# A second, channel-major load of x with its deviations sent through DRAM as a row, and rank products in single passes

**Trace summary.** One profiled execution on the slowest core, in us unless ns is written; L12 is line 12 of the kernel. 1 busy time (PEld: TensorE's weight loads), 2 busy tenths in 40 slices (PEclk: granted clock), 3 DMA queues, 4 the chain that ended last, 5 costly groups with the idle time before them and its releaser, 6 DMA issues.

```text
span 1975.2 us, 36825 instructions
## 1 busy us (share of the span) xinstructions
PE 1879.0 (95%) x8981; PEld 1312.4 (66%) x8981; DVE 1487.6 (75%) x6675; ACT 1600.4 (81%) x3068; POOL 1361.5 (69%) x1094
## 2 busy tenths in 40 slices
PE   3999999999999999997499999999999999999996
PEld 2666666666666666664377777777777777777774
DVE  5687787778777877776377777777777777777775
ACT  3787878787878788775298999998999998999995
POOL 2267666766776676667467777777777777777775
PEclk9999999999999999999599999999999999999998
DMA  6022222222222222111566666766666666666662
GB/s 181 25 66 68 67 70 67 68 66 68 71 66 66 67 72 67 59 50 50 193 202 207 201 209 209 213 207 207 202 208 210 213 208 205 203 211 211 213 207 76
DMA packets 121094, 272.93 MB, mean 138 GB/s; under 512 B 26084, under 2 KB 34685, under 8 KB 120882
## 3 DMA queue, kind: packets, MB, share of 16 engines
q1 hardware_dynamic: 85680, 209.91, 35.2%
q0 software_dynamic: 32000, 58.87, 8.6%
q10 hardware_dynamic: 3202, 1.80, 0.4%
HBM read 204.47 MB, written 66.98 MB: 137 GB/s over the span
## 4 chain that ended last, share of the span: by engine, by line
PE 91%; ACT 2%; issue 2%; POOL 2%; DVE 1%; DMA 1%; ACTq 0%; SPq 0%; POOLq 0%; DVEq 0%
PE y_ps L994 13%; PE mix_ps L1113 7%; PE mix_ps L1114 7%; PE mix_ps L1115 7%; PE mix_ps L1026 5%; PE turn_ps L973 4%; PE mix_ps L1013 4%; PE mix_ps L1020 4%; PE turn_ps L1099 4%; PE up_ps L1099 4%; PE turn_ps L1100 4%; PE turn_ps L1101 4%; PE up_ps L1100 4%; PE up_ps L1101 4%; PE tok_ps L1122 3%; PE up_ps L986 3%
## 5 line engine op out<-in xcount | busy, mean ns | idle before, releaser
L458 POOL DMA_INDIRECT out<-out_sb,idx x412 | 425.6, 1033 | 267.8 <-DVE out_sb L918 159.0
L874 DVE TENSOR_TENSOR g_lo<-g,g_hi 128x512 fp32r<-128x512 f32 x618 | 424.2, 687 | 201.4 <-ACT g_hi L588 201.1
L431 POOL DMA_INDIRECT sorted_rows<-rows,pos x392 | 382.4, 976 | 119.0 <-issue 104.2
L588 ACT CAST g_hi<-g 128x512 fp32r<-128x512 f32 x618 | 380.7, 616 | 13.1
L447 POOL TENSOR_TENSOR ex<-euler,rows 128x16 f32<-128x16 f32 x103 | 305.1, 2962 | 10.0 <-DMA rows<-sorted_rows 9.6
L994 PE MATMUL y_ps<-g,d_mlp 128*100 128x512 f32 x588 | 295.5, 597 | 9.1 <-ACT y_sb L535 8.5
L1113 PE MATMUL mix_ps<-g_hi,ew 128*96 128x512 f32 x618 | 244.8, 396 | 0.3 <-DVE g_lo L874 0.2
L1114 PE MATMUL mix_ps<-g_hi,ew 128*96 128x512 f32 x618 | 244.5, 396 | 0.0
L1115 PE MATMUL mix_ps<-g_lo,ew 128*96 128x512 f32 x618 | 244.3, 395 | 0.0
L526 ACT ACTIVATE g<-up_ps 128x512 f32<-128x512 f32 x294 | 172.8, 605 | 68.3 <-PE up_ps L987 67.8
L985 PE MATMUL up_ps<-y_hi,w_hi 98*128 98x512 f32 x294 | 214.4, 729 | 1.8 <-DVE y_lo L793 1.8
(11 more groups left out here) (177 smaller groups left out, 4173.5 us busy)
## 6 DMA issues: line engine op xcount, KB each, us to landing
ew<-expert_w SPq DMA_DIRECT2D x206, 384.0 KB, 4.1
ew<-expert_w SPq DMA_DIRECT2D x206, 288.5 KB, 3.6
rows<-sorted_rows SPq DMA_DIRECT2D x103, 394.0 KB
x_in<-in_x SPq DMA_DIRECT2D x49, 384.0 KB, 3.1
out<-out_sb,idx POOLq DMA_INDIRECT x412
sorted_rows<-rows,pos POOLq DMA_INDIRECT x392, 2.5
sorted_rows<-pad_rows SPq DMA_DIRECT2D x11, 394.0 KB, 4.9
expert_w<-w_hi SPq DMA_DIRECT2D x4, 192.0 KB, 2.4
```

The source lines that it names most:

```text
L431: pool.indirect_dma_start(out=sorted_rows[:, :], out_offset=bass.IndirectOffsetOnAxis(ap=pos[:, r, s:s + 1], axis=0), in_=rows[:, r, s, :] ...
L458: pool.indirect_dma_start(out=out_rows, out_offset=bass.IndirectOffsetOnAxis(ap=idx[:, r, s:s + 1], axis=0), in_=out_sb[:, r, s, :], in_of ...
L588: act.copy(g_hi[:, n % PART_RING, :], g[:, n % G_RING, :]).then_inc(hi_done, 1)
L874: dve.tensor_tensor(g_lo[:, n % PART_RING, :], g[:, n % G_RING, :], f(g_hi[:, n % PART_RING, :]), ALU.subtract).then_inc(lo_done, 1)
```

**Timings so far.**

| what | value |
|---|---|
| median of 3 runs | 1977.77 us (1976.39 to 1978.71) |
| profiled execution, own time | 1976.94 us |
| its span | 1975.2 us |
| 90 to 900 us (phase 1, 810 us): busy PE / DVE / ACT / POOL | 802.19 / 638.02 / 645.63 / 562.79 us |
| the same stretch: granted TensorE clock, DMA share, GB/s | 1.00, 0.20, 66 |
| 970 to 1975 us (phase 2, 1005 us): busy PE / DVE / ACT / POOL | 985.41 / 768.12 / 886.69 / 727.57 us |

**Task.**

```python
x = x + _L0_conv_ref(_ln_c(x), ...)       # _ln_c: (v - mean) / sqrt(var + 1e-6) over 96 channels
t = _to_tokens(x)
t = t + _L0_ffn_ref(_ln_t(t), ...)

def _L0_conv_ref(x, A, Bm, Cm, ...):
    w = windows(x)                         # (windows, 49, 96)
    w = _ln(w, ln1_w, ln1_b)
    xB = w @ Bm
    for each of the 49 steps: h = xB[step] + h @ A; out[step] = h @ Cm
    xr = back from windows(out)
    y = _ln(xr, ln2_w, ln2_b)
    y = gelu(y @ W1 + b1) @ W2 + b2        # 96 -> 384 -> 96
    return xr + y

def _L0_ffn_ref(x, ...):
    probs = softmax(x @ gate_w + gate_b)
    masked = probs kept for the top 2, divided by their sum
    y[e] = gelu(x @ w1[e] + b1[e]) @ w2[e] + b2[e]    # 96 -> 384 -> 96, 4 experts
    return sum over e of masked[e] * y[e]
```

**Change tried.** x is loaded a second time with channels on partitions (x_chan, laid out on the host as the tokens of the tile, subtile by subtile). The reciprocal deviations of a tile (rstd), one per token, are written to DRAM as a row of 1,024 and read back to all 96 channel partitions; VectorE multiplies the two into x_t. Subtracting the mean is moved into the weights: each column of the scaled Bm has its mean taken away once, at the start. The normalisation of x on ScalarE, its transposes on TensorE and its copy from PSUM leave the kernel. The VectorE half of the normalisation of rows moves to ScalarE. The rank products take fp32r operands, and down(p, 3) stands behind up(p, 5).

```diff
+            def load_x_t(t):
+                if t >= XT_RING:
+                    sp.wait_ge(x_t_ok, t - XT_RING + 1)
+                sp.dma_start(x_raw_t[:, t % XT_RING, :], x_chan[t, :, :]).then_inc(x_t_loaded[t % XT_RING], 16)
+
+            def turn_rstd(t):
+
+                sp.wait_ge(rstd_xt_ok, t + 1)
+                sp.dma_start(rstd_rows[t, :].rearrange("(p s) -> p s", s=SUBS), rstd_xt[:, t % 2, 0, :]).then_inc(rstd_saved, 16)
+                if t >= 1:
+                    sp.wait_ge(x_t_ok, t)
+                sp.wait_ge(rstd_saved, 16 * (t + 1))
+                sp.dma_start(rstd_t[:, :], rstd_rows[t:t + 1, :].to_broadcast([C, TOK])).then_inc(rstd_t_loaded, 16)
...
-            for t in range(X_RING):
+            for t in range(XT_RING):
                 load_x(t)
+                load_x_t(t)
+            for t in range(XT_RING, X_RING):
+                load_x(t)
+                if t - XT_RING < XT_RING:
+                    turn_rstd(t - XT_RING)
...
-            for t in range(X_RING, TILES):
-                load_x(t)
+            for t in range(XT_RING, TILES):
+                load_x_t(t)
+                if t + X_RING - XT_RING < TILES:
+                    load_x(t + X_RING - XT_RING)
+                turn_rstd(t)
...
-                    pool.wait_ge(x_n_ok, t - 1)
+                    pool.wait_ge(rstd_saved, 16 * (t - 1))
...
-            def normalise_x(t, part):
-                if part == 0:
-                    act.wait_ge(shift_x_ok, t + 1)
-                    if t >= 2:
-                        act.wait_ge(x_turned, t - 1)
-                for s in range(part * HALF_SUBS, (part + 1) * HALF_SUBS):
-                    ins = act.activation(x_n[:, t % 2, s, :], x_in[:, t % X_RING, s, :], ACT.Identity,
-                                         scale=rstd_xt[:, t % 2, 0, s:s + 1], bias=shift_x[:, t % 2, s:s + 1])
-                if part == 1:
-                    ins.then_inc(x_n_ok, 1)
...
             def normalise_rows(t):
                 act.wait_ge(shift_t_ok, t + 1)
-                for s in range(HALF_SUBS, SUBS):
+                for s in range(SUBS):
                     ins = act.activation(rows[:, t % ROW_RING, s, COL_T:COL_ID], rows[:, t % ROW_RING, s, COL_X2:COL_BELOW], ACT.Identity,
-                                         scale=rstd_xt[:, t % 2, 1, s:s + 1], bias=shift_t[:, s - HALF_SUBS:s - HALF_SUBS + 1])
+                                         scale=rstd_xt[:, t % 2, 1, s:s + 1], bias=shift_t[:, s:s + 1])
                 ins.then_inc(t_n_ok, 1)
...
-                if tile(p + 2):
-                    normalise_x(p + 2, 0)
...
-                if tile(p + 2):
-                    normalise_x(p + 2, 1)
...
-                    act.wait_ge(x_turned, p + 3)
-                    if p + 2 >= 1:
-                        act.wait_ge(h_summed, p + 2)
-                    act.copy(x_t[0:C, :], turn_ps[0:C, :]).then_inc(x_t_ok, 1)
...
+                dve.scalar_tensor_tensor(b_aug[0:C, 0:C], in0=mix_ps[0:C, EXPERTS:CG], scalar=-1.0 / C, in1=b_sc[:, :],
+                                         op0=ALU.mult, op1=ALU.add)
...
-            def shift_of_x(t):
-                if t >= 2:
-                    dve.wait_ge(x_n_ok, t - 1)
-                dve.scalar_tensor_tensor(shift_x[:, t % 2, :], in0=moment[:, LN_X, :, 0], scalar=-1.0, in1=rstd_xt[:, t % 2, 0, :],
-                                         op0=ALU.mult, op1=ALU.mult).then_inc(shift_x_ok, 1)
+            def deviation_of_x(t):
                 dve.tensor_tensor(dev_x[:, t % DEV_RING, :], var_eps[:, LN_X, :], rstd_xt[:, t % 2, 0, :], ALU.mult).then_inc(dev_ok, 1)
 
             def shift_of_rows(t):
                 if t >= 1:
                     dve.wait_ge(t_n_ok, t)
-                dve.scalar_tensor_tensor(shift_t[:, :], in0=moment[:, LN_T, HALF_SUBS:, 0], scalar=-1.0,
-                                         in1=rstd_xt[:, t % 2, 1, HALF_SUBS:], op0=ALU.mult, op1=ALU.mult).then_inc(shift_t_ok, 1)
-
-            def normalise_rows(t):
-                for s in range(HALF_SUBS):
-                    ins = dve.tensor_scalar(rows[:, t % ROW_RING, s, COL_T:COL_ID], rows[:, t % ROW_RING, s, COL_X2:COL_BELOW],
-                                            moment[:, LN_T, s, 0:1], rstd_xt[:, t % 2, 1, s:s + 1], ALU.subtract, ALU.mult)
+                dve.scalar_tensor_tensor(shift_t[:, :], in0=moment[:, LN_T, :, 0], scalar=-1.0,
+                                         in1=rstd_xt[:, t % 2, 1, :], op0=ALU.mult, op1=ALU.mult).then_inc(shift_t_ok, 1)
+
+            def scale_x(t):
+                i = t % XT_RING
+                dve.wait_ge(x_t_loaded[i], 16 * (t // XT_RING + 1))
+                dve.wait_ge(rstd_t_loaded, 16 * (t + 1))
+                if t >= 1:
+                    dve.wait_ge(h_summed, t)
+                dve.tensor_tensor(x_t[0:C, :].rearrange("c (s p) -> c s p", s=SUBS), x_raw_t[:, i, :].rearrange("c (s p) -> c s p", s=SUBS),
+                                  rstd_t[:, :].rearrange("c (p s) -> c s p", s=SUBS), ALU.mult).then_inc(x_t_ok, 1)
...
+                dve.wait_ge(score_counted, t + 1)
+                dve.tensor_copy(count_r[:, :], count[:, :, SUBS - 1]).then_inc(count_ok, 1)
...
+                if tile(p + 2):
+                    scale_x(p + 2)
                 if tile(p):
                     add_x2(p, 0)
...
+                    deviation_of_x(p + 3)
                 if tile(p - 1):
                     shift_of_rows(p - 1)
                     gate(p - 1)
-                    normalise_rows(p - 1)
...
-                    pe.wait_ge(score_counted, p - 1)
-                    pe.matmul(tok_ps[:, 0:TYPES], earlier[:, :], count[:, :, SUBS - 1], start=True, stop=True)
-                    pe.matmul(tok_ps[:, TYPES:2 * TYPES], ones[:, :], count[:, :, SUBS - 1], start=True, stop=True).then_inc(
-                        ranked, 1)
+                    pe.wait_ge(count_ok, p + 1)
+                    pe.matmul(tok_ps[:, 0:TYPES], earlier_r[:, :], count_r[:, :], start=True, stop=True)
+                    pe.matmul(tok_ps[:, TYPES:2 * TYPES], ones_r[:, :], count_r[:, :], start=True, stop=True).then_inc(ranked, 1)
...
+                    up(p, 5)
                     down(p, 3)
-                    up(p, 5)
-                if tile(p + 2):
-                    turn.take(pe, x_t_ok, p + 3)
-                    pe.wait_ge(x_n_ok, p + 3)
-                    to_channels(x_n[:, (p + 2) % 2, :, :]).then_inc(x_turned, 1)
-                if tile(p):
                     turn_y(p, 0)
...
+        "x_chan": win.reshape(TILES, P, SUBS, C).transpose(0, 3, 2, 1).reshape(TILES, C, TOK),
```

More of the change, by code:

```diff
@@ L58 @@
 X_RING = 5
+XT_RING = 2
 DEV_RING = 4
@@ L99, in take, with build_program @@
         self.freed = (sem, value)
-def build_program(nc, x, up_w, state_w, turned_w, mlp_down_w, down_w, gate_w, up_b, gate_b, down_b, ln_wb, out):
+def build_program(nc, x, x_chan, up_w, state_w, turned_w, mlp_down_w, down_w, gate_w, up_b, gate_b, down_b, ln_wb, out):
     ctx = ExitStack()
@@ L115, in build_program @@
     sorted_rows = nc.dram_tensor("sorted_rows", (SPARE + SPARE_BLOCKS * BLK, ROW), F32, kind="Internal").ap()
+    rstd_rows = nc.dram_tensor("rstd_rows", (TILES, TOK), F32, kind="Internal").ap()
     expert_w = nc.dram_tensor("expert_w", (EXPERTS * P, EW), F32, kind="Internal").ap()
@@ L130, in build_program @@
         w_sc = sb("w_sc", [C, COL_E])
+        b_sc = sb("b_sc", [C, C])
         b_aug = sb("b_aug", [C + 1, CG])
@@ L147, in build_program @@
         earlier = sb("earlier", [P, P])
+        earlier_r = sb("earlier_r", [P, P], F32R)
+        ones_r = sb("ones_r", [P, P], F32R)
         ones = sb("ones", [P, P])
@@ L160, in build_program @@
         x_in = sb("x_in", [P, X_RING, SUBS, C])
-        x_n = sb("x_n", [P, 2, SUBS, C])
+        x_raw_t = sb("x_raw_t", [C, XT_RING, TOK])
+        rstd_t = sb("rstd_t", [C, TOK])
         x_t = sb("x_t", [C + 1, TOK])
@@ L177, in build_program @@
         shift_r = sb("shift_r", [P, SUBS])
-        shift_x = sb("shift_x", [P, 2, SUBS])
-        shift_t = sb("shift_t", [P, HALF_SUBS])
+        shift_t = sb("shift_t", [P, SUBS])
         dev_x = sb("dev_x", [P, DEV_RING, SUBS])
@@ L188, in build_program @@
         count = sb("count", [P, TYPES, SUBS])
+        count_r = sb("count_r", [P, TYPES], F32R)
         base = sb("base", [P, TYPES])
@@ L229, in build_program @@
         x_loaded = [sem(f"x_loaded{i}") for i in range(X_RING)]
+        x_t_loaded = [sem(f"x_t_loaded{i}") for i in range(XT_RING)]
+        rstd_saved, rstd_t_loaded = sem("rstd_saved"), sem("rstd_t_loaded")
         const_step = sem("const_step")
@@ L234, in build_program @@
         expert_saved, mlp_loaded = sem("expert_saved"), sem("mlp_loaded")
-        x_turned, h_summed, xr_summed, xr_turned = (sem(n) for n in ("x_turned", "h_summed", "xr_summed", "xr_turned"))
+        h_summed, xr_summed, xr_turned = (sem(n) for n in ("h_summed", "xr_summed", "xr_turned"))
```

(16 more changed lines are left out.)

**Outcome.** Run time went down by 0.84%.

The changed kernel takes 1960.77 us (1959.36 to 1963.47) against 1977.3 us before: ratio 0.9916, 95% interval 0.9906 to 0.9927, so 16.5 us or 0.8% faster. The predicted time was 1964 us.

What follows compares the result with a forecast made beforehand. The prediction took ScalarE's chain through GELU 5, almost as long as TensorE's work, as the limit. About 0.2 us (rank pair) and 0.1 us (queueing) give 0.3 us a tile, 15 us; less some 2 us of prologue: 1964 us, range 1940 to 1975.

Steps and rivals of the forecast that it cites:

- a second chain: Phase 1, ScalarE: GELU 4, eight normalisations of xr, GELU 5, then TensorE's last down product; claimed almost as long as TensorE's work.
- spared about 2.6 us a tile: ScalarE: 3.07 us normalising x and a 1.03 us copy go, 1.53 us for rows come; mostly where it waits anyway.
- the plain sum: Phase 1, TensorE: every cycle removed counted as gained, 1.2 us a tile, 59 us over 49 tiles, 1919 us; not expected.
- The cheaper rank products: TensorE's rank pair, on the chain: claimed to gain about 0.2 us a tile.
- The 0.1 us of queueing ahead of the last down product: TensorE, between the weight load at 515.06 and the last down product: about 0.1 us a tile gained.
- The start: Prologue: loads of the first tiles by channels and the first round trips may cost some 2 us.
- The multiplication on VectorE: New work per tile on VectorE: about 1.2 us by the like-sized y_lo subtraction, falling into an existing wait.
- The 2.4 us a tile that VectorE waited for the turned y: VectorE's wait in each tile, 2.4 us, claimed to take in the new multiplication.
- The round trip through DRAM: Deviations written to DRAM and read back: claimed to have most of a tile's time; a late broadcast was the main slower risk.

**Why the prediction was right.**

**The main cause.** The kernel got 16.5 us faster (1977.3 to 1960.8 us), and nearly all of its steady part comes from the smallest piece of the change: the two rank products in single passes. They take 0.23 us a tile off TensorE at a place that lies on the loop that sets the tile's length: the products of TensorE up to the fifth up product, then GELU 4, the normalisations of xr and GELU 5 on ScalarE, then the last down product, the transposes of xr and the copy to y_hi, which the next tile's up products need. With this piece alone the kernel before went from 18.03 to 17.80 us a tile and took 1968.0 us; the whole change without it kept 17.99 us a tile and took 1971.4 us. The rest of the change, the new path of x above all, is by far the larger part of the code and gives 0.04 us a tile and 3 us at the start.

**Counting TensorE's work would have been wrong, as the prediction said.** TensorE was busy for 99% of phase 1, and the change takes about 1.2 us a tile off it, which would be 59 us. The prediction held that a second chain is as long: ScalarE runs GELU 4, eight normalisations of xr and GELU 5 in that order, and the last down product needs GELU 5. In the profile after, that stretch takes 3.66 us as before, and TensorE idles for 0.99 us where the transposes of x stood. ScalarE, spared about 2.6 us a tile by the change, mostly waited in their place, as the prediction said: its wait for the product with Bm grew by 1.4 us a tile (60.8 to 115.3 us over 39 tiles). Of 1.2 us taken off TensorE 0.25 us came through. The Trainium skill (Perfetto Trace Analysis, "Tensor Engine Instruction (MATMUL, LD_WEIGHTS)") calls the execution queues of ScalarE, VectorE and GpSimd strictly first in, first out; the trace agrees: GELU 5's input was there at 502.33 us, the normalisations ended at 504.84 us, and it ran behind all eight.

**That this order is the limit is shown, not only read.** With GELU 5 moved ahead of the normalisations, and nothing else changed, the changed kernel took 1921.8 us, 16.95 us a tile: the wait for GELU 5 was gone and 0.43 us of waiting for the normalised xr took its place. The same order (with the sixth up product ahead of the fourth down product, as in the change) in the kernel before took 1975.3 us, 17.98 us a tile. So the work taken off TensorE and ScalarE is worth having, but only in an order that lets the loop use it: the change without its rank products gave 0.04 us a tile, the order alone 0.05 us, and the order on top of the whole change 0.83 us. With the new order on both sides the whole change is worth 1.03 us a tile (17.98 to 16.95 us) and 53 us in all (1975.3 to 1921.8 us), close to the 1.2 us and 59 us of the plain sum. So that sum was not wrong about the work, but about the order that it stood in. What most likely held the reordered kernel before back is read from its timeline, not tested apart: the copy of the turned x, behind the normalisations of xr, ends just before the transposes of xr, which waited 0.34 us for it, and the transposes of x were still TensorE's to do.

**The cheaper rank products were sized right:** 0.2 us predicted, 0.23 us measured.

**The 0.1 us of queueing ahead of the last down product came out smaller.** The prediction expected the last down product to start that much sooner after GELU 5, once it no longer queues behind the down product ahead of it. It did: before, its first instruction was the third of four in a row, 0.43 us apart from 514.32 us, so it started at about 515.18 us, 0.17 us behind the end of GELU 5; after, it started 0.06 us behind it (505.32 to 505.38). But from its start to the transposes of xr it then took 0.94 us (505.38 to 506.32), where it had taken 0.86 us (515.18 to 516.04). From the end of GELU 5 to the copy of y_hi it was 2.11 us before (515.01 to 517.12) and 2.07 us after (505.32 to 507.39): 0.04 us are left of the 0.1. With 0.25 us a tile in place of 0.3 the steady gain was 12.2 us instead of 15.

**The start was forecast with the wrong sign.** The prediction allowed 2 us more for the first loads and round trips; the first y_hi copy came 3.0 us earlier (47.9 to 44.9 us). In the kernel before, the first tile of x went through 2.97 us of normalisation, 1.92 us of transposes and a copy of 1.01 us one after the other, and its first product with Bm began at 31.18 us. After, the read of the deviations was issued at 17.63 us and landed 3.6 us later, before VectorE came to the multiplication (25.16 us, 1.99 us long), and the product began at 27.25 us, 3.9 us earlier. The second tile has no copy of x in its way either, which gave 0.8 us more. The prediction looked at the transfers that the start gains, and not at the serial chain that it loses.

Part of this gain is hidden in the pair of profiles. The first product with Cm, sixteen instructions, took 2.03 us before and 3.74 us after, 1.7 us more, with a granted clock of 1.00 in both stretches. It took 3.7 us in the profile of every other kernel run here; in the kernel before with only the two orders changed, whose start is otherwise that of the kernel before, the first y_hi copy came at 49.7 us. Against that one the start gained 4.8 us. Why this product was fast in the one profile is not known.

**That 1964 us came so near is partly luck:** two misses, 3 us less in the tiles and 5 us more at the start (3 us gained where 2 us were to be lost), partly cancel.

**The multiplication on VectorE was undersized, without effect.** 1.2 us was predicted from a subtraction of the same size; it took 2.03 us. One operand is read with a stride of 32 bytes. Read contiguously it took 1.22 us, and the kernel's time did not move (1959.3 against 1960.8 us, intervals of the ratio 0.9897 to 0.993 and 0.9906 to 0.9927): VectorE spent most of the 0.8 us waiting for y_hi. The 2.4 us a tile that VectorE waited for the turned y, which the prediction counted on, made the miss harmless. The Trainium skill (SBUF — State Buffer, "Door 1: The DMA port swizzle") states lines of 16 bytes, with a penalty for each access that moves to another line; a stride of 32 bytes does so with every element, and the two lengths agree with that; no other stride was run.

**The round trip through DRAM was in time, as forecast.** The broadcast was issued at 505.41 us and landed 4.3 us later, and the multiplication that used it began about 10 us after that, in the next tile; the extra transfers (DMA share 0.20 before and 0.37 after in phase 1) show as no wait of TensorE.

**The order of the two products on TensorE was worth nothing.** With the fourth down product back ahead of the sixth up product the kernel took 1960.8 us: 0.17 us of waiting for the copied y returned, and the wait for GELU 5 shrank instead.

Open: what bounds a tile at 16.95 us once GELU 5 runs first. TensorE is busy for 633.67 of 650 us there and its one wait is the 0.43 us a tile, so its own work is the likeliest bound, but no run tested it. Not tried either is the new order in the kernel before with the cheaper rank products alone; so what they and the path of x each add to the 0.83 us is not separated.

**What to carry to other kernels.**

When an engine is 99% busy, look for a second chain of nearly the same length before pricing work taken off it: here ScalarE released the next product at 515.01 us, 0.05 us ahead of its weight load, under a TensorE that seemed full. Price each piece of a change by whether it stands on the loop or in its shadow; 0.23 us on the loop was worth more than 1 us in the shadow. Work taken off in a shadow can be made worth something by reordering the engine that casts it: one swap on ScalarE gave 39 us, and in the kernel without the work taken off, with the same order on both engines, 2 us. And before a gain of a few microseconds is read off two profiles, compare the same instructions in both: sixteen instructions at the start took 2.03 us in one and 3.7 us in all others.

**What the runs showed of the hardware.**

- A float32 multiplication of 96x1024 on VectorE took 1.22 us with both operands contiguous in SBUF and 2.03 us with one of them at a stride of 32 bytes.
- A rank product of 6 columns showed as two instructions with float32 operands and as one with fp32r; from the first of the pair to what followed was 0.37 us before and 0.14 us after.
- A row of 4 KB broadcast from DRAM to 96 partitions (384 KB) landed 4.3 us after its issue, about as long as the 384 KB load with channels on partitions took (4.9 us).
- The same sixteen float32 instructions of the first product with Cm took 2.03 us in one profile and 3.74 to 3.75 us in the seven others, at a granted clock of 1.00 in all eight. In steady state they took 2.01 us.
